# State-space stage: C's rows one state ahead and last in TensorE's order, three decays ahead of the Silu block, other states on GpSimd

**Trace summary.** How to read it: one execution, slowest core, us unless ns; L and a number is a source line. 1 busy time by engine, 2 the same in 40 slices (tenths; PEclk the granted TensorE clock), 3 DMA queues, 4 the chain that set the end, 5 groups by cost and what they waited for, 6 DMA issues and landing times. The chain is left out here.

```text
span 2844.1 us, 42760 instructions
## 1 busy us (share of the span) xinstructions
PE 2346.5 (83%) x15946; PEld 1378.2 (48%) x15946; DVE 1907.8 (67%) x4350; ACT 1226.4 (43%) x2009; POOL 647.7 (23%) x612
## 2 busy tenths in 40 slices
PE   5756888888776999996899899879599998986698
PEld 2232333333243444433677677644377777764443
DVE  2346777777846777765889888723688888971332
ACT  4555555555642222243444444335244444433332
POOL 0004677777730000002111222100222221210000
PEclk9877888888887999997899988889698889987699
DMA  1000000000010000000222222210122222221000
GB/s 36 0 10 1 0 0 1 1 1 0 0 45 0 0 0 1 0 28 22 47 46 52 51 46 46 46 27 0 26 51 49 46 46 46 46 46 29 0 0 29
DMA packets 280814, 65.81 MB, mean 23 GB/s; under 512 B 272969, under 2 KB 274466, under 8 KB 280226
## 3 DMA queue, kind: packets, MB, share of 16 engines
q1 hardware_dynamic: 280610, 63.09, 11.1%
HBM read 44.20 MB, written 18.86 MB: 22 GB/s over the span
## 5 line engine op out<-in xcount | busy, mean ns | idle before, releaser
L991 POOL TENSOR_TENSOR ma_hc<-ma_state,ma_c 128x508 f32<-128x508 f32 x256 | 297.1, 1186 | 231.5 <-DVE ma_state L1091 169.9
L2174 DVE TENSOR_TENSOR fw_lane_x<-fw_lane_x,fw_lane_p 128x126 f32<-128x126 f32 (+22 forms) x992 | 298.7, 301 | 25.7
L2181 DVE TENSOR_TENSOR fw_lane_p<-fw_lane_a,fw_lane_x 128x126 f32<-128x126 f32 (+22 forms) x992 | 271.8, 274 | 33.4 <-DMA fw_lane_a<-fw_a_dram 7.9
L846 PE MATMUL ma_ps_y<-ma_hc,const 128*128 128x508 f32 x480 | 240.8, 632 | 0.8 <-POOL ma_hc L991 0.8
L1091 DVE TENSOR_TENSOR_SCAN ma_state<-ma_da,ma_ps_dbx 128x510 f32<-128x510 f32 x176 | 203.9, 1199 | 13.1 <-DVE ma_ps_dbx L1078 8.5
L1196 ACT ACTIVATE ex_sig<-ex_gate,ex_gate_scaled 128x508 f32<-128x508 f32 x128 | 87.5, 683 | 275.4 <-PE ex_gate L1166 275.4
L2025 ACT ACTIVATE fw_u_new<-fw_p 64x512 f32<-64x512 f32 x128 | 75.6, 590 | 213.9 <-PE fw_p L1880 177.7
L1756 PE MATMUL fw_p<-fw_w,xn 128*127 128x512 f32 (+1 forms) x384 | 142.2, 516 | 30.6 <-POOL fw_x_t L1703 21.0
L1078 DVE TENSOR_TENSOR ma_ps_dbx<-ma_ps_b,ma_dtx 128x508 f32<-128x508 f32 x176 | 112.5, 685 | 76.3 <-PE ma_ps_b L820 75.3
L1699 POOL MEMSET fw_k_rows<- 128x512 f32 x4 | 2.1, 524 | 666.9 <-POOLq L81 666.9
L846 PEld LDWEIGHTS ma_ps_y<-ma_hc,const 128*128 128x128 f32 x480 | 95.3, 202 | 111.0 <-issue 92.3
(11 more groups left out here) (319 smaller groups left out, 5163.0 us busy)
## 6 DMA issues: line engine op xcount, KB each, us to landing
fw_lane_a<-fw_a_dram SPq DMA_DIRECT2D x64, 256.0 KB, 3.8
fw_a_dram<-fw_a_t SPq DMA_DIRECT2D x128, 64.0 KB, 1.9
fw_x_dram<-fw_lane_x SPq DMA_DIRECT2D x64, 128.0 KB, 2.9
fw_x_rows<-fw_x_dram SPq DMA_DIRECT2D x128, 64.0 KB, 2.2
fw_x_t<-fw_x_dram SPq DMA_DIRECT2D x128, 64.0 KB, 2.3
x_in<-in_x SPq DMA_DIRECT2D x4, 512.0 KB
ex_gate_up<-in_gate_up SPq DMA_DIRECT2D x1, 2048.0 KB
out<-h SPq DMA_DIRECT2D x1, 2032.0 KB, 6.2
```

The source lines that it names most:

```text
L846: pe.matmul(y_sum[h][:, 0:W2], k.ident, hc[(2 * n + h) % 8][:, :], start=False, stop=n == DS - 1).then_inc(s["y_add"], 2 if n - 1 in PAIRE ...
L991: pool.tensor_tensor(two(hc[m % 8][:, :]), state[m % 4][:, :, 1:L + 1], two(c_kept[n % 4][:, :]), ALU.mult).then_inc(s["hc"], 1)
L2174: dve.tensor_tensor(below, below, p, ALU.add).then_inc(inverted[j], 1)
L2181: dve.tensor_tensor(p, lane_a[1 - par][:, j:j + 1, j + 1:BLOCK].to_broadcast(shape), lane_x[1 - par][:, 0:shape[1], j:j + 1].to_broadcast( ...
```

**Starting point.**

| | before |
|---|---|
| median of 3 runs | 2849.71 us |
| the profiled execution, its span | 2846.05 us, 2844.1 us |
| granted TensorE clock, mean | 0.889 |
| PE, DVE, ACT, POOL busy, whole span | 2346.5, 1907.8, 1226.4, 647.7 us |
| one tile's stretch, 535 to 606 us: PE, DVE, ACT, POOL busy | 56.96, 54.85, 42.47, 51.57 us of 71.00 |
| scans on DVE (L1091), 256 in two groups | 203.9 and 92.9 us, about 1.2 us each |
| products with C on POOL (L991), 256 | 297.1 us, 1186 ns each |

**Computes.**

```python
xact = silu(conv(xin)); z = ...
dt, Bmat, Cmat = split(xact @ x_proj)
dt = softplus(dt @ dt_proj + bias); A = -exp(A_log)
def step(h, t):
    dA = exp(dt_t[:, :, None] * A[None])
    dBx = (dt_t * x_t)[:, :, None] * B_t[:, None, :]
    h = h * dA + dBx
    y = einsum('bds,bs->bd', h, C_t)
    return h, y
y = (ys + xact * D) * silu(z)
return einsum('ble,de->bld', y, out_proj)
```

**Modification.** TensorE issues C's row n+1 (before: n+2) and B's row for pooled state n+2 (before: n+3) at the end of iteration n, after the step and y's sums. ScalarE copies C's row n and B's row n+2 after decay n, and makes decays 9, 10 and 11 around the Silu block: 9 and 10 before it, 11 right behind. The pooled states are 2, 4, 7, 11, 13 instead of 2, 4, 7, 10, 12. Four of the steps go one state later.

```diff
-        POOLED = (2, 4, 7, 10, 12)
+        POOLED = (2, 4, 7, 11, 13)
+        SILUS = 10
...
-                        10: lambda: bc_rows(t, q), 11: lambda: dt_rank(t, q),
+                        11: lambda: bc_rows(t, q), 12: lambda: dt_rank(t, q),
...
-                pooled_row(t, u, 2)
-                c_row(t, u, 1)
                 for n in range(DS):
                     if n + 1 < DS:
                         b_row(t, u, n + 1)
-                    pooled_row(t, u, n + 3)
-                    if n + 2 < DS:
-                        c_row(t, u, n + 2)
                     if n in steps:
                         steps[n]()
                     if n == 2 and before:
                         output(t - 1)
                     if n > 1:
                         y_adds(t, u, n - 2)
+                    pooled_row(t, u, n + 2)
+                    if n + 1 < DS:
+                        c_row(t, u, n + 1)
...
-                return {5: lambda: keep_z(t, q), 9: lambda: silus(t, q),
-                        11: lambda: high_parts(t, q), 12: lambda: keep_rank(t),
-                        13: lambda: middle_parts(t, q), 15: lambda: softplus(t)}
+                return {5: lambda: keep_z(t, q), 12: lambda: high_parts(t, q), 13: lambda: keep_rank(t),
+                        14: lambda: middle_parts(t, q), 15: lambda: softplus(t)}
...
-                keep_c(0)
-                keep_b(2)
...
+                def decay(n):
...
+                act.wait_ge(s["dt"], 2 * (t + 1))
+                for n in range(DS):
+                    if n not in (SILUS, SILUS + 1):
+                        decay(n)
+                    if n == SILUS - 1:
+                        decay(n + 1)
+                    if n in steps and n == 5:
                         steps[n]()
-                    if n + 1 < DS:
-                        keep_c(n + 1)
-                        keep_b(n + 3)
-                    if n in steps and n >= 10:
+                    keep_c(n)
+                    keep_b(n + 2)
+                    if n == SILUS - 1:
+                        if more:
+                            silus(t + 1, 1 - u)
+                        decay(n + 2)
+                    if n in steps and n > 5:
                         steps[n]()
...
-                return {12: lambda: rest_parts(t, q), 14: lambda: low_parts(t, q), 15: lambda: steps_of_time(t, q)}
+                return {13: lambda: rest_parts(t, q), 14: lambda: low_parts(t, q), 15: lambda: steps_of_time(t, q)}
```

More of the change, by code:

```diff
@@ L932, in ahead @@
             def ahead(t, q):
-                return {5: lambda: keep_z(t, q), 9: lambda: silus(t, q),
-                        11: lambda: high_parts(t, q), 12: lambda: keep_rank(t),
-                        13: lambda: middle_parts(t, q), 15: lambda: softplus(t)}
-            for f in ahead(0, 0).values():
+                return {5: lambda: keep_z(t, q), 12: lambda: high_parts(t, q), 13: lambda: keep_rank(t),
+                        14: lambda: middle_parts(t, q), 15: lambda: softplus(t)}
+            first = ahead(0, 0)
+            first.pop(5)()
+            silus(0, 0)
+            for f in first.values():
                 f()
@@ L955, in keep_b @@
                             .then_inc(s["c_kept"], 1)
-                keep_c(0)
-                keep_b(2)
-                act.wait_ge(s["dt"], 2 * (t + 1))
-                for n in range(DS):
+                def decay(n):
                     for h in HV:
@@ L965, in tile @@
                             act.wait_ge(s["scan"], max(done + 2 * n - 7 + h, 0))
-                        decay = dbx[h] if n in POOLED else da[h][n % 4]
-                        act.activation(decay[:, :, 1:L + 1], two(dt[u][h][:, :]), ACT.Exp,
+                        dst = dbx[h] if n in POOLED else da[h][n % 4]
+                        act.activation(dst[:, :, 1:L + 1], two(dt[u][h][:, :]), ACT.Exp,
                                        scale=a[:, h, n:n + 1]).then_inc(s["da"], 1)
-                    if n in steps and n < 10:
-                        steps[n]()
-                    if n + 1 < DS:
-                        keep_c(n + 1)
-                        keep_b(n + 3)
-                    if n in steps and n >= 10:
+                act.wait_ge(s["dt"], 2 * (t + 1))
[5 more added lines that the diff above has]
+                    if n in steps and n == 5:
+                        steps[n]()
+                    keep_c(n)
[5 more added lines that the diff above has]
+                    if n in steps and n > 5:
                         steps[n]()
```

**After the run.** Change in run time: -0.46%.

The changed kernel takes 2838.24 us (median of 5 runs, 2833.0 to 2843.83); the kernel before took 2853.45 us in the runs beside them. The ratio is 0.9954, 95 % interval 0.9937 to 0.9971. The kernel before spreads widely: its median was 2849.21 us (21 runs, 2842.62 to 2858.15) and 2847.27 us (17 runs) beside the later experiments.

A forecast was written before the change was run, and what follows sets the result against it. The prediction took VectorE to set the pace in the state-space stage; its gains and new waits summed to likeliest 2.5 to 3 us more idle per tile, about 20 us over 7 full tiles, giving 2870 us, range 2822 to 2902.

The forecast's parts named there:

- the move: At each tile's start, decay 0 no longer waits for a row of B: some 0.8 us per tile gained.
- The coupling: ScalarE makes decay n+1 only after copying B's row n+2, which TensorE issues after its step and y's sums of iteration n.
- before state 3: VectorE's wait before scan 3, behind output, skip and a y sum: about 4.9 us, against 3.2 us before state 5 earlier.
- before state 6: VectorE's wait from iteration n=5, behind two conv taps and a sum on TensorE: about 3 us.
- before state 12: VectorE's wait from n=11, behind B and C's projection and a sum: 3.5 us, up to 6.5 us with slow passes.
- The Silu part: Decays 9 and 10 before the Silu block: about 3.6 us more VectorE work covers it; about 3 of 3.95 us remain.
- the sum: VectorE's idle per tile, 17 to 20 us against 16: likeliest 2.5 to 3 us more, about 20 us over 7 tiles.

**Why the prediction was wrong.**

The forecast was 2870 us, 20 us slower, with a range from 2822 that held the 2838.24 us; the sign was wrong, and that the range held the time is due to its width.

**The main cause of the gain is a wait in the second tile, and not what the forecast summed.** Of the 5.95 us by which the stage got shorter, 5.38 lie in the second tile (75.51 to 70.13) and next to nothing in the tiles from the fourth on (71.59 to 71.68 against 71.68). In the kernel before, ScalarE made the first decay of each tile behind a copy of B's row, and that row stood behind the last tile's y sums on TensorE; in the second tile, where these sums were late, VectorE waited 4.13 us for it. The change makes decay 0 ahead of the copies, and that wait is gone. With this move alone the kernel took 0.994 of its time (0.9927 to 0.9953), with 13.9 us less in the stage. The prediction saw the move and gave it 0.8 us per tile. That term was mis-sized twice: it was read from one settled tile and not from the second, and a settled tile does not shrink by the wait that goes, as 0.9 us less wait made it 1.7 us shorter on average.

How the gain of the whole change divides among its parts is not shown. With decay 0 first and the new row order, but the Silu block as before, the kernel took 0.9992 of its time, so there the gain of decay 0 was given back. With only the other pooled states and the new places of the Silu block and its decays, the second tile went to 72.16 us and its first wait to 1.46 us, as the y sums ahead of it took 3.67 us in place of 6.34. In the whole change, by an estimate from the timeline, decay 0 behind the copy of B's row would start at 317.71 us in place of 314.04 and its scan 0.8 us behind it, some 2.1 us later than it did; the whole change with decay 0 put back was not run.

**The coupling that the prediction put against it is real, and takes back most of what decay 0 brings.** The prediction said that each decay n+1 would stand behind the copy of B's row n+2, and that behind TensorE's step and y sum. The trace shows 3.81 us before state 3 (said: 4.9), 2.29 us before state 6 (about 3) and 5.35 us before state 12 (3.5 to 6.5). The new row order with decay 0 first took 2846.15 us, 14.9 us above decay 0 alone; with the four decays moved ahead of the copies the changed kernel went to 2825.95 us, 0.9933 of the kernel before.

**The Silu part** (three decays made around the Silu block, other pooled states). About 3 of 3.95 us of wait behind the block were to remain; 3.06 remained. The part alone took 2841.2 us, 0.9977 (0.9964 to 0.9991) of the kernel before.

**The step that failed** is the sum, "up to 4 us more, in the likeliest case 2.5 to 3 us, over 7 full tiles". Idle time in a settled tile came out at 16.15 us against 15.95, under the 17 to 20 us that were estimated, and the tile at 71.67 us against 71.68. Two terms were too large, before state 3 by 1.1 us and before state 6 by 0.7 us; in the first the skip took 2.34 us, not 2.70. With 0 instead of 2.5 to 3 us a tile, the second tile's 5.4 us, which the sum did not hold, and 4.0 us in the experts decide, and both go the other way.

**Four of the microseconds in the profile came from code that was not touched.** The part of the experts behind the stage is 362.3 us instead of 366.3. The page's rows of its matmuls, before and then after, show the same counts, waits of the same length and lower means:

```profile
L1157 PE MATMUL ex_total<-ex_weighted,ex_down 128*128 128x508 f32 x256 | 131.6, 596 | 10.8 <-DVE ex_weighted L1221 10.8
L1166 PE MATMUL ex_gate<-xn,ex_gate_up 128*128 128x508 f32 x256 | 133.0, 602 | 5.1 <-PEq L81 5.1
```

```profile
L1165 PE MATMUL ex_total<-ex_weighted,ex_down 128*128 128x508 f32 x256 | 130.7, 592 | 10.8 <-DVE ex_weighted L1229 10.8
L1174 PE MATMUL ex_gate<-xn,ex_gate_up 128*128 128x508 f32 x256 | 131.8, 596 | 5.1 <-PEq L81 5.1
```

Among eight profiled executions this part was 362.3 and 362.6 us in two (the whole change; decay 0 alone) and 366.3 or 366.4 us in six. Over exactly this part TensorE is busy 4.0 us less, in the same 845 matmuls, and the mean granted clock is 0.99 in place of 0.98 (windows, before and then after):

```profile
880.60:1246.90 366.30, 356.81 (x845) 154.33 (x846) 281.31 (x390) 88.74 (x129) 0.00 (x0) 0.98 0.00 0
873.20:1235.50 362.30, 352.82 (x845) 152.95 (x846) 281.39 (x390) 88.74 (x129) 0.00 (x0) 0.99 0.00 0
```

Why two executions are spared is open, and that the change did it is not shown: the kernel before itself took 2834.97 and 2838.34 us in two of its 17 later executions, at a mean clock of 0.897 and 0.894 over the whole kernel, against 0.893 or less in the other fifteen.

**The clock is the likely reason why the waits do not add up.** TensorE's granted clock is at 0.50 (1.2 GHz) in the settled tile behind stretches in which TensorE had little to do (in the changed kernel it stood 4.62 us ahead of the projection of B and C). In the changed kernel (windows: stretch, length, busy time of PE, PEld, DVE, ACT and POOL with instructions, then the clock) the output and the projection of B and C run at 0.50, behind the waits for VectorE and for the Silu block, and sums behind them at 1.00 (2.4 GHz):

```profile
463.10:466.40 3.30, 3.30 (x5) 1.30 (x4) 3.30 (x4) 1.89 (x3) 3.30 (x4) 0.50 0.00 0
468.70:470.30 1.60, 1.60 (x5) 0.58 (x4) 0.00 (x0) 0.00 (x0) 0.00 (x0) 1.00 0.00 0
504.70:508.00 3.30, 3.30 (x5) 1.28 (x4) 1.53 (x3) 0.34 (x1) 3.30 (x4) 0.50 0.00 0
515.30:517.00 1.70, 1.70 (x5) 0.67 (x4) 1.64 (x3) 1.70 (x4) 1.46 (x2) 1.00 0.00 0
```

Four passes of one shape take 3.59 us there and 1.87 us elsewhere. The Trainium skill ("TensorE: Matmul & The Clock Gate", Part 1 on the clock gate) says that the gate knows a half and a full rate, and that activity lifts the throttle; the 0.50 and 1.00 of these rows agree. Which passes fall under the lower clock differs from kernel to kernel, as with the eight y sums of 6.34 and 3.67 us ahead of the second tile. With decay 0 alone the tiles took turns (the same view of that kernel, two tiles in a row):

```profile
386.90:455.88 68.98, 55.86 (x133) 22.25 (x132) 55.48 (x64) 42.62 (x70) 51.52 (x45) 0.90 0.00 0
455.88:526.87 70.99, 57.88 (x133) 23.00 (x132) 55.47 (x64) 42.59 (x70) 51.60 (x45) 0.88 0.00 1
```

The same 133 matmuls take 55.86 us at a mean of 0.90 and 57.88 us at 0.88, and the tile is 2.01 us longer. VectorE's busy time is the same to 0.01 us, so the difference goes with TensorE's.

**What to carry to other kernels.**

Put work that others wait for ahead of a copy that waits for a third engine, in each in-order program: decay 0 ahead of B's copy gave 0.6 %, and the same fault made anew in three places gave most of it back (2846.15 us, where decay 0 alone took 2831.28). Read the first repetitions of a loop too, not only a settled one. Where an engine's clock falls after its own pauses, price a removed wait by a run: here 0.9 us of wait was worth 1.7 us a tile, and 0.69 us of added work a tile cost nothing in the settled tile and 3.8 us in the stage.

**What was not expected of the hardware.**

The settled tiles of kernels with different waits agree: 71.68 us before, 71.68 with the Silu part alone, 71.68 at the end of the whole change, 71.67 as the mean of three tiles with a product of 0.69 us added, and 71.67, too, as the mean of the three lengths (71.56, 72.01, 71.45) that the new row order goes round in without the Silu part. It is not so in every order: with decay 0 alone the tiles go round in two lengths (68.95, 71.00), and with the decays ahead of the copies they take 68.7 to 70.2 us. That the clock's falls and rises go round with the tile is seen in the rows; that they hold the length fast is an argument, not shown, since no run could hold the clock still. The untouched experts' part took 4.0 us less in two of eight executions, with as much less busy time of TensorE and a clock of 0.99 in place of 0.98; what decides it is open.
